# Multiplying x by M with Strassen's seven products for each pair of 128-token blocks

### What is the reference?

```python
def cond(x, language_ids, W, Wr, A, B):              # x: 2048 tokens x 1024 features, float32
    base = einsum('btd,od->bto', x, W)
    logits = einsum('btd,ed->bte', x, Wr) + one_hot(language_ids, 8)[:, None, :] * 5.0
    topw, topi = top_k(logits, 2)
    gates = sum(one_hot(topi, 8) * softmax(topw)[..., None], axis=-2)
    h = einsum('btd,erd->bter', x, A)                # 8 experts of rank 16
    return base + 2.0 * einsum('bter,bte,eor->bto', h, gates, B)

def ffn(x, lora_A, lora_B, W, bias, lora_weights):
    h = einsum('bsd,nrd->nbsr', x, lora_A)
    lora_out = einsum('nbsr,nor->bso', h, lora_B * (2.0 * lora_weights)[:, None, None])
    return einsum('bsd,od->bso', x, W) + bias + lora_out

out = x + ffn(cond(x, itok, cond_W, Wr, A, B), lora_A, lora_B, ffn_W, bias, lora_weights)
```

### What does the change do?

The 2048 tokens are taken as eight pairs of 128. For each pair, x is a 2 x 2 matrix of blocks A11 to A22 (token halves by halves of the inner dimension), and M is one of 512 x 512 blocks B11 to B22. In place of eight block products there are seven, with four sums of blocks of x (S1 to S4, on GpSimd) and four of blocks of M (T1 to T4, on VectorE and GpSimd, while M is made). x is now the stationary side and M the moving one, so the output lies with tokens on the partitions; x is loaded twice, transposed for the products and as it is for the sum at the end. P1 is copied and added to three quarters of the output, and the bank that holds P6 is read into one quarter before P7 is added in the same bank, which is read into another before P4 is; the others add up in PSUM. The matmuls for h come in couples (272 and 136 columns), one after every third matmul of P5, P4 and P3, for the next pair; those of the first pair stand alone. The 18 blocks of M are made in another order, the loops over tiles are unrolled, and nearly all buffers are placed by hand in one arena.

```diff
+BLOCKS = [(0, 0), (1, 0), (2, 0), (0, 1), (1, 1), (2, 1), (3, 0), (3, 1), (4, 0), (4, 1), (5, 0), (5, 1),
+          (6, 0), (6, 1), (7, 0), (8, 0), (8, 1), (7, 1)]
+M_BANK = [0, 2, 1, 3, 4, 5] + [n % 6 for n in range(6, len(BLOCKS))]
...
+A_KINDS = ("A11", "A12", "A21", "A22")
+S_KINDS = ("S1", "S2", "S3", "S4")
+PRODUCTS = ("P1", "P2", "P3", "P4", "P5", "P6", "P7")
+LEFT = {"P1": "A11", "P2": "A12", "P3": "S4", "P4": "A22", "P5": "S1", "P6": "S2", "P7": "S3"}
+RIGHT = {"P1": B11, "P2": B21, "P3": B22, "P4": "T4", "P5": "T1", "P6": "T2", "P7": "T3"}
...
+            def t2_t4(p):
+                pool.wait_ge(m_dve_read, DVE_AFTER[(B22, p), "t3"])
+                pool.wait_ge(m_act_read, max(ACT_AFTER[(B11, p), "raw"], ACT_AFTER[(B21, p), "raw"]))
+                b11, b21, t3 = (m_raw[p][:, i, :] for i in (0, 1, 2))
+                nc.gpsimd.tensor_tensor(b11, t3, b11, ALU.add).then_inc(t2_raw, 1)
+                pool.wait_ge(t2_raw, p + 1)
+                nc.gpsimd.tensor_tensor(b21, b21, b11, ALU.subtract).then_inc(t4_raw, 1)
...
+            def sums(q):
+                pool.wait_ge(x_loaded["A11"], 16 * (q + 1))
+                pool.wait_ge(x_loaded["A21"], 16 * (q + 1))
+                if q >= 1:
+                    pool.wait_ge(x_lo_done["S3"], q)
+                nc.gpsimd.tensor_tensor(s3_raw[:, :], x_raw["A11"][:, :], x_raw["A21"][:, :], ALU.subtract)\
+                  .then_inc(s_summed["S3"], 1)
+                pool.wait_ge(x_loaded["A22"], 16 * (q + 1))
+                pool.wait_ge(x_lo_done["A21"], q + 1)
+                pool.wait_ge(s_summed["S3"], q + 1)
+                nc.gpsimd.tensor_tensor(x_raw["A21"][:, :], x_raw["A21"][:, :], x_raw["A22"][:, :], ALU.add)\
+                  .then_inc(s_summed["S1"], 1)
+                pool.wait_ge(x_lo_done["A11"], q + 1)
+                pool.wait_ge(s_summed["S1"], q + 1)
+                nc.gpsimd.tensor_tensor(x_raw["A11"][:, :], x_raw["A21"][:, :], x_raw["A11"][:, :], ALU.subtract)\
+                  .then_inc(s_summed["S2"], 1)
+                pool.wait_ge(x_loaded["A12"], 16 * (q + 1))
+                pool.wait_ge(x_lo_done["A12"], q + 1)
+                pool.wait_ge(s_summed["S2"], q + 1)
+                nc.gpsimd.tensor_tensor(x_raw["A12"][:, :], x_raw["A12"][:, :], x_raw["A11"][:, :], ALU.subtract)\
+                  .then_inc(s_summed["S4"], 1)
...
+            def with_bias(q):
+                pool.wait_ge(nat_loaded[q % 2], 32 * (q // 2 + 1))
+                if q == 0:
+                    pool.wait_ge(bias_loaded, 16)
+                for s in range(SUBS):
+                    row = x_nat[:, q % 2, s, :]
+                    nc.gpsimd.tensor_tensor(row, row, bias_row[:, :], ALU.add).then_inc(xb_ready[s], 1)
+            def add_p1(q):
+                for n in (12, 22, 21):
+                    quarter = x_nat[:, q % 2, n // 10 - 1, halves[n % 10 - 1]]
+                    pool.wait_ge(p1_copied, q + 1)
+                    pool.wait_ge(xb_ready[n // 10 - 1], q + 1)
+                    nc.gpsimd.tensor_tensor(quarter, quarter, p1_copy[:, :], ALU.add).then_inc(with_p1[n], 1)
...
+            for q in range(PAIRS):
+                add_p1(q)
+                if q + 1 < PAIRS:
+                    sums(q + 1)
+                    with_bias(q + 1)
...
+            def add_bank(q, n, bank, done):
+                quarter = x_nat[:, q % 2, n // 10 - 1, halves[n % 10 - 1]]
+                nc.vector.tensor_tensor(quarter, ps[:, 3 * (q % 2) + bank, :], quarter, add).then_inc(done, 1)
...
+            for q in range(PAIRS):
+                sum_of_h(1, q)
+                gate(q)
+                dve.wait_ge(product_done["P6"], q + 1)
+                dve.wait_ge(with_p1[12], q + 1)
+                add_bank(q, 12, 1, with_p6)
+                if q + 1 < PAIRS:
+                    lo_x("A11", q + 1)
+                    lo_x("A21", q + 1)
+                    lo_x("A22", q + 1)
+                lo_x("S4", q)
+                dve.wait_ge(g_hi_done, q + 1)
+                nc.vector.tensor_tensor(g_lo[:, :], ps[:, T_BANK, 0:3 * P], g_hi[:, :].bitcast(f32), sub)\
                   .then_inc(g_lo_done, 1)
+                if q + 1 < PAIRS:
+                    lo_x("A12", q + 1)
+                dve.wait_ge(product_done["P7"], q + 1)
+                dve.wait_ge(with_p1[22], q + 1)
+                add_bank(q, 22, 1, with_p7)
+                if q + 1 < PAIRS:
+                    lo_x("S2", q + 1)
+                    lo_x("S3", q + 1)
+                dve.wait_ge(rank22, q + 1)
+                dve.wait_ge(with_p7, q + 1)
+                add_bank(q, 22, 2, c_done[22])
+                if q + 1 < PAIRS:
+                    lo_x("S1", q + 1)
+                dve.wait_ge(rank11, q + 1)
+                add_bank(q, 11, 0, c_done[11])
+                dve.wait_ge(rank21, q + 1)
+                dve.wait_ge(with_p1[21], q + 1)
+                add_bank(q, 21, 1, c_done[21])
+                if q + 1 < PAIRS:
+                    sum_of_h(0, q + 1)
+                dve.wait_ge(rank12, q + 1)
+                dve.wait_ge(with_p6, q + 1)
+                add_bank(q, 12, 2, c_done[12])
...
-                for i, (m, fx, c) in enumerate(products):
-                    nc.tensor.matmul(dst, m[:, c, cols], fx[:, par, c, :], start=(i == 0), stop=False)
-                    if ob == 0:
-                        for n in range(SUBS * 2 * KD * i // len(products), SUBS * 2 * KD * (i + 1) // len(products)):
-                            h_and_logits(t, par, n)
...
+            def h_steps(q):
                 for s in range(SUBS):
-                    ins = nc.tensor.transpose(ps[:, T_BANK, s * P:(s + 1) * P], gh[:, s, :], ident[:, :])
+                    dst = ps[:, H_BANK[s], 0:2 * HR]
+                    for c in range(KD):
+                        kind = f"A{s + 1}{c // KH + 1}"
+                        x, k = op_of(kind, q), c % KH
+                        if c == 0 and q >= 1:
+                            if s == 0:
+                                pe.wait_ge(hl_ready[0], q)
+                            else:
+                                pe.wait_ge(g_lo_done, q)
+                        if k == 0:
+                            pe.wait_ge(x_lo_done[kind], q + 1)
+                        nc.tensor.matmul(dst, x[:, 0, k, :], aw[:, c, :], start=(c == 0), stop=False)
+                        ins = nc.tensor.matmul(dst[:, HR:2 * HR], x[:, 1, k, :], aw[:, c, 0:HR],
+                                               start=False, stop=(c == KD - 1))
+                        if c == KD - 1:
+                            ins.then_inc(h_product[s], 1)
+                        yield
...
+            def product(q, name, bank, first, steps):
+                x, dst = op_of(LEFT[name], q), ps[:, 3 * (q % 2) + bank, :]
+                pe.wait_ge(x_lo_done[LEFT[name]], q + 1)
+                n = 0
+                for terms in (((1, 0), (0, 1)), ((0, 0),)):
+                    for c in range(KH):
+                        for i, j in terms:
+                            ins = nc.tensor.matmul(dst, x[:, i, c, :], right(RIGHT[name], c, j),
+                                                   start=(first and n == 0), stop=(n == 3 * KH - 1),
+                                                   skip_group_check=True)
+                            n += 1
+                            if n % 3 == 0:
+                                next(steps, None)
+                ins.then_inc(product_done[name], 1)
+            def low_rank(q, g, h, bank, done, steps):
+                dst, cols = ps[:, 3 * (q % 2) + bank, :], slice(g * P, (g + 1) * P)
+                pe.wait_ge(g_lo_done, q + 1)
+                nc.tensor.matmul(dst, g_lo[:, cols], bf[:, h, 0, :], start=False, stop=False, skip_group_check=True)
+                nc.tensor.matmul(dst, g_hi[:, cols], bf[:, h, 1, :], start=False, stop=False, skip_group_check=True)
+                nc.tensor.matmul(dst, g_hi[:, cols], bf[:, h, 0, :], start=False, stop=True, skip_group_check=True)\
+                  .then_inc(done, 1)
+                next(steps, None)
+            pe.wait_ge(aw_lo_done, 2)
+            for _ in h_steps(0):
+                pass
+            for q in range(PAIRS):
+                none = iter(())
+                steps = h_steps(q + 1) if q + 1 < PAIRS else none
+                if q == 0:
+                    pe.wait_ge(m_dve_read, dve_reads_to(len(BLOCKS) - 1))
+                if q >= 2:
+                    pe.wait_ge(c_done[11], q - 1)
+                product(q, "P1", 0, True, none)
+                if q >= 2:
+                    pe.wait_ge(c_done[21], q - 1)
+                if q == 0:
+                    pe.wait_ge(t_lo_done, t_done("T4", KH - 1))
+                product(q, "P6", 1, True, none)
+                pe.wait_ge(p1_copied, q + 1)
+                product(q, "P2", 0, False, none)
+                pe.wait_ge(gh_diff_ready, q + 1)
+                for g in range(3):
```

(179 more changed lines are left out.)

579 lines of the change are left out of this document (327 added, 252 removed).

### Where does the old version spend its time?

The page is one execution under the profiler, slowest core; times in us unless marked ns, Lnnn a source line. Parts: engine busy times, 40 slices in busy tenths (PEclk is TensorE's granted clock), DMA queues, the critical chain, the costliest instruction groups (busy, mean ns, idle before and its releaser), DMA issues.

```text
span 349.9 us, 4211 instructions
## 1 busy us (share of the span) xinstructions
PE 343.9 (98%) x1632; PEld 289.0 (83%) x1632; DVE 82.1 (23%) x203; ACT 57.0 (16%) x90; POOL 117.7 (34%) x77
## 2 busy tenths in 40 slices
PE   6999999999999999999999999999999999999996
PEld 5788888888888898888898888889888889888884
DVE  2964411011011105031013230110503101323010
ACT  3664312113032100500000130000050000000000
POOL 0679452023216800069410019820005951000400
PEclk9999999999999999999999999999999999999999
DMA  7686315003105200031060021025003100002101
GB/s 219 255 253 188 111 63 180 0 2 120 60 1 160 80 0 2 0 121 63 30 233 39 0 98 54 30 84 216 0 0 120 60 30 30 0 0 84 66 30 60
DMA packets 10675, 27.46 MB, mean 78 GB/s; under 512 B 1704, under 2 KB 1704, under 8 KB 10664
## 3 DMA queue, kind: packets, MB, share of 16 engines
q1 hardware_dynamic: 10664, 27.31, 22.6%
HBM read 18.92 MB, written 8.39 MB: 78 GB/s over the span
## 4 chain that ended last, share of the span: by engine, by line
PE 97%; DMA 1%; SPq 0%; DVE 0%; ACT 0%; issue 0%
PE ps L648 51%; PE ps L590 9%; PE ps L592 9%; PE ps L586 9%; PE ps L634 5%; PE ps L636 2%; PE ps L663 2%; PE ps L664 2%; PE ps L665 2%; PE ps L564 1%; PE ps L566 1%; PE ps L568 1%; DMA coef<-in_lora_weights 1%; PE ps L658 0%; DVE stage L544 0%; ACT m_hi L248 0%
## 5 line engine op out<-in xcount | busy, mean ns | idle before, releaser
L648 PE MATMUL ps<-fx_hi,m_lo 128*128 128x512 f32 x256 | 101.1, 395 | 0.0
L648 PE MATMUL ps<-fx_lo,m_hi 128*128 128x512 f32 x256 | 100.9, 394 | 0.0
L382 POOL TENSOR_TENSOR stage<-fx_hi,fx_lo 128x512 f32<-128x512 f32 x32 | 40.5, 1288 | 142.5 <-DMA out_t<-stage 141.8
L648 PE MATMUL ps<-fx_hi,m_hi 128*128 128x512 f32 x256 | 68.8, 393 | 0.0
L336 POOL TENSOR_TENSOR fx_lo<-raw,fx_hi 128x1024 fp32r<-128x1024 f32 (+1 forms) x28 | 53.7, 1942 | 27.9 <-ACT fx_hi L275 17.6
L590 PE MATMUL ps<-fx_lo,w_hi 128*128 128x512 f32 x144 | 56.1, 390 | 0.0
L586 PE MATMUL ps<-fx_hi,w_lo 128*128 128x512 f32 x144 | 56.0, 389 | 0.0
L648 PEld LDWEIGHTS ps<-fx_hi,m_lo 128*128 128x128 f32 x256 | 48.1, 188 | 8.8
L648 PEld LDWEIGHTS ps<-fx_hi,m_hi 128*128 128x128 f32 x256 | 48.1, 188 | 8.7
L648 PEld LDWEIGHTS ps<-fx_lo,m_hi 128*128 128x128 f32 x256 | 48.1, 188 | 8.6
L544 DVE SCALAR_TENSOR_TENSOR stage<-ps,bias_col,stage 128x512 f32<-128x512 f32 x32 | 23.2, 752 | 105.3 <-PE ps L665 105.3
(11 more groups left out here) (65 smaller groups left out, 205.0 us busy)
## 6 DMA issues: line engine op xcount, KB each, us to landing
raw<-in_x SPq DMA_DIRECT2D x16, 512.0 KB, 3.7
out_t<-stage SPq DMA_DIRECT2D x32, 256.0 KB, 2.0
raw<-in_w_blocks SPq DMA_DIRECT2D x9, 512.0 KB, 3.3
raw<-in_ffn_w SPq DMA_DIRECT2D x8, 512.0 KB, 4.2
stage<-in_lora_a SPq DMA_DIRECT2D x2, 256.0 KB, 4.4
stage<-in_lora_b SPq DMA_DIRECT2D x2, 256.0 KB, 4.7
raw<-in_a SPq DMA_DIRECT2D x1, 512.0 KB, 3.8
wr_raw<-in_wr SPq DMA_DIRECT2D x1, 32.0 KB, 3.6
```

The source lines that it names most:

```text
L382: nc.gpsimd.tensor_tensor(stage[:, ob % STAGES, :], fx_hi[:, par, ob, :].bitcast(f32), fx_lo[:, par, ob, :].bitcast(f32), ALU.add).then_in ...
L648: nc.tensor.matmul(dst, m[:, c, cols], fx[:, par, c, :], start=(i == 0), stop=False)
```

### How long did it take before?

| | before |
|---|---|
| median of runs | 351.65 us |
| the profiled execution | span 349.9 us |
| PE (TensorE matmul) busy | 343.9 us, 98%, 1632 instructions |
| DVE (VectorE) busy | 82.1 us, 23% |
| ACT (ScalarE) busy | 57.0 us, 16% |
| POOL (GpSimd) busy | 117.7 us, 34% |
| granted TensorE clock | 9 tenths or more in all 40 slices |
| DMA | 27.46 MB, mean 78 GB/s |
| chain that ended last | PE 97%, line 648 (the features) 51% |

### Faster or slower?

Run time went up by 3.8%.

The changed kernel takes 364.4 us (median of four runs, 364.35 to 366.22) against 351.66 us before: the ratio is 1.0376, 95% interval 1.0352 to 1.0401. It is slower by 12.7 us, where 332.6 us was forecast.

A forecast was written before the change was run, and what follows sets the result against it. TensorE, busy without a gap, was taken to bound the kernel: 351.65 - 21.3 (fewer matmuls) + 2.2 (1.2 for eight more transposes, perhaps 1 for passage and waits) = 332.55, rounded 332.6 us; range 329 to 340 us.

The forecast's parts named there:

- TensorE bounds the kernel, and 96 matmuls fewer are 21.3 us less: TensorE, busy without a gap, sets the time; features need 672 matmuls instead of 768, at 0.222 us each: 21.3 us less.
- the 25.5 that were put: Predicted TensorE time of one pair: 96 matmuls at 0.222 us plus 16 couples at 0.25 us, about 25.5 us.
- The couples for h cost 0.25 us wherever they stand: Matmuls for h on TensorE: about 0.25 us per couple, also when spread among long matmuls; no gain counted.
- What is added elsewhere fits beside TensorE: In each pair, GpSimd's 13.8 us and VectorE's some 15 us fit; gates and P6 end about 7.3 us, before P7 at 8.4.
- The passage and the waits between products: perhaps 1 us: On TensorE, going from M to the first pair and waiting between products adds perhaps 1 us in all.
- The strongest way to the other side: Copying and adding P1 and P6 before P7 ends late: 3 us idle per pair, 24 us back, about 355 us; slower 0.05.

### Why was the prediction wrong?

The main cause: VectorE's steps up to the gates stand still while GpSimd adds P1 (and, in the first pair, the bias), so the gates end after TensorE needs them, in each of eight pairs. With those two additions of GpSimd cut to 8 columns (the sums of the other columns left out) and all else the same, the kernel took 338.0 us in place of 364.4; with P1's addition alone cut, 344.2.

- **TensorE bounds the kernel, and 96 matmuls fewer are 21.3 us less.** Right for TensorE's own work. Where nothing holds it up, a pair takes 26.15 us, against the 25.5 that were put (its terms, 96 x 0.222 + 16 x 0.25, give 25.3). The pitch is 0.227 us, not 0.222: 88 matmuls began in the 20 us that were counted, and the 90 has also two that were still running. The kernel before had the same pitch, so the saving was, if anything, larger: 96 x 0.227 = 21.8 us.

- **The couples for h cost 0.25 us wherever they stand.** Right: in a later pair of the changed kernel three long matmuls with a couple take 0.93 us, that is 0.93 - 3 x 0.227 = 0.25.

- **What is added elsewhere fits beside TensorE; the gates and P6 are ready at 7.3 us of the pair, before P7 at 8.4.** This is the step that failed. The durations were right for each engine alone, but they were added up per engine as if VectorE and GpSimd did not meet. Measured in the fourth pair, the gates end 9.9 us after P1 begins and P6 is added at 10.5; four steps of 0.17 us took 1.04, 1.02, 1.20 and 1.22 us, 3.8 us more, three while GpSimd added P1 and the last beside its sum for S3. With P1 added only after the gates (and P6 ahead of it), the same four steps took 0.16 to 0.18 us, the gates ended after 6.1 us, 3.8 us sooner, and P6 was added at 6.7, so the estimate was good for a VectorE left alone. The Trainium skill, page SBUF — State Buffer, section SBUF: two separate sides, states that VectorE and GpSimd share a pair of ports under an exclusive lock, which a VectorE step with two SBUF inputs (against a GpSimd step that reads SBUF) or in a two-port mode must hold, and the one that comes second "fully blocks". The traces agree: the addition from PSUM takes 0.68 us with GpSimd at work or not, the low part of S3 from two tiles in SBUF 2.88 us beside a bias step of 2.85 us, and 0.69 us when that step was cut. That it is a port, and not something else the two share, no run here shows by itself. The kernel before already held one such step, which the prediction left out: line 458 took 2458 ns beside a GpSimd step of 2.39 us, line 530 on as many columns, also with both operands in SBUF, 287 ns; after the change the step of line 458 met no GpSimd step and took 294 ns.

```profile
L530 DVE TENSOR_TENSOR gh<-hl,gates 128x128 f32<-128x128 f32 x16 | 3.6, 287 | 0.1
...
L458 DVE TENSOR_TENSOR lang<-rank,ids_rank 128x128 f32<-128x128 f32 x1 | 2.5, 2458 | 0.1
```

- **The passage and the waits between products: perhaps 1 us.** Mis-sized by a factor of about ten. From the first h matmul to the first transposes took 23.9 us, where 36 x 0.227 + 16 x 0.24 = 12.0 us are TensorE's work: 2.4 us of waiting for A21, 6.3 us for the first gates (the low parts ahead of them were held up by the bias steps of 2.85 us, their first steps by P1's additions), and nearly 3 us because after the first of these waits the granted clock fell to 0.50, 1.2 GHz: eight couples took 0.44 us each in place of 0.24 and six long matmuls 0.43. With P1's product put between the halves of h, but the bias where it was, the wait for the gates became 9.6 us and the kernel took 364.1 us; with GpSimd's bias and P1 of that pair after the gates as well, the passage took 14.4 us. With the two additions cut to 8 columns it still took 17.4 us: those 5.4 us over TensorE's work, most of them the wait for A21 and the lower clock behind it, are not GpSimd's additions, and they are what the 338.0 us of that run have over the forecast.

- **The sum.** From the first transposes to the last, seven pairs took 203.2 us, 20.1 us more than 7 x 26.15; the passage took 11.9 us more than TensorE's work. Together 32.0 us, and 364.4 - 332.6 is 31.8.

- **The strongest way to the other side** named the right place (the turn-round of P1 and P6 ahead of P7) and the right size for a later pair (3 us; measured 2.85). But it gave no mechanism for it, a slower kernel was given 5%, and it did not reckon with the way from M to the first pair; its own sum, 332.6 + 24, is 356.6 us and not 355.

- **Not the causes:** leaving out 6 MB of loads of x left the time at 366.0 us and the wait for the gates at 15.8 us; and how much GpSimd works is by itself no cause, since with P1 added after the gates and S4 made before the pair the kernel took 342.7 us with GpSimd as busy as in the changed one.

The idea pays once the order is right: with P1's addition after the gates, S4 and A12 earlier, and the first pair arranged in the same way, the kernel took 338.6 us, 0.9642 (0.9628 to 0.9656) of the time before. Most of what is left to the 332.6 that was forecast lies ahead of the third transposes: 14.8 us to the first, 28.4 to the second and 26.5 to the third, against 12.0, 26.15 and 26.15, 5.4 us together.

### What carries over to other kernels?

Don't add up VectorE and GpSimd as two free engines: mark the VectorE steps with both operands in SBUF (and, as seen here, TENSOR_SCALAR from SBUF to SBUF), and price each by what GpSimd does at that moment, since a step of 0.17 us can take as long as the GpSimd step that it meets. Keep GpSimd still while a chain of small VectorE steps leads to TensorE, and give it the stretches in which VectorE reads PSUM. A stretched step is shown as busy: compare the mean of one line on two tiles, or of two steps of one shape, before looking for a wait. The trace of the kernel before had one such pair of steps, from which this price could have been read.

### What did the runs show of the hardware?

- Not every VectorE step is held. Beside GpSimd's P1 additions TENSOR_SCALAR on 2 columns took 1.04 us (0.17 alone), though it has a single tensor in SBUF, while RECIPROCAL kept its 0.17 us, TENSOR_REDUCE its 0.17 (beside those of the first pair) and, beside GpSimd steps of any kind, the additions from PSUM into SBUF their 0.68.
- GpSimd is held up as well: the bias step of 128 x 1024 took 2.85 us beside low parts with two tiles in SBUF, and 2.39 us in the first pair of the version that took 338.6 us, where it met only a VectorE step that reads PSUM. P1's additions took a mean of 1.31 us in the changed kernel and 1.55 in that version, where most stand beside low parts.
- After idle times of 2.4 and 6.3 us TensorE's granted clock fell to 0.50, that is 1.2 GHz, for about 6.8 us each, also in stretches in which it worked again. The length of one idle time does not settle it. In the changed kernel the 1.5 us of the second pair was followed by a dip of 3.4 us, the same 1.5 us of five later pairs by none; and the same 2.4 us for A21 brought none in the profiled execution of the version in which VectorE adds P1 from PSUM in every pair. In that of the version of 338.6 us, with idle times of 2.1 and 1.2 us, there was none.
